# Two-layer cross-attention block: bulk loads moved behind the context's stores, and gate products, maxima and a low part reordered in the last stage

## What was changed

At the start SyncE issues the loads of x tiles 4 to 7 (256 KB each), of the v weights and of the q weights (two cuts of 1 MB each) later: v behind the stores of context groups 0 and 1, x tiles 4 and 5 behind group 2, the q weights and x tiles 6 and 7 behind group 3. The high copies (ScalarE), low parts (VectorE) and remaining low parts (GpSimd) of the q weights go behind tile 1 of k; before, they stood behind tile 0 of v (ScalarE, VectorE) and of k (GpSimd). In the last stage tile 0's gate products go ahead of its first turn; tile 7's go behind its `am` product, one half before and one half after the last `amT` turn. VectorE takes tile 0's maximum ahead of the low part of the context (`mc_lo`), and ScalarE runs one exponential of a single column ahead of the loop.

```diff
@@ -1158,6 +1158,13 @@
                     if i == KH - 1:
                         fill_done(mm, ("qm", b, m))
 
+            def gate_products(t, some):
+                if 0 in some:
+                    claim(pe, ("gate", t), A1)
+                for k in some:
+                    three(pe, banks[A1][:, :], both(actT_hi, actT_lo, slice(None), k, slice(t * P, (t + 1) * P)),
+                          both(wgT_hi, wgT_lo, slice(None), k, slice(None)), k == 0, False)
+
             for n in range(T + 2):
                 if n < T:
                     b = n // TB
@@ -1184,6 +1191,8 @@
                     fill_done(mm, ("amT", n - 2))
                 if 1 <= n <= T:
                     t = n - 1
+                    if t == 0:
+                        gate_products(t, range(KH))
                     pe.wait_ge(exp_done, t + 1)
                     for h in range(2):
                         acc = claim(pe, ("attnT", t, h), (W1, W0)[h])
@@ -1191,6 +1200,8 @@
                             m = 4 * h + k
                             mm = pe.transpose(acc[:, k * P:(k + 1) * P], attn[:, t % 2, m * P:(m + 1) * P], ident[:, :])
                         fill_done(mm, ("attnT", t, h))
+                if n == T + 1:
+                    gate_products(T - 1, range(KH // 2, KH))
                 if n >= 2:
                     t = n - 2
                     wait_emptied(pe, ("amT", t))
@@ -1209,10 +1220,8 @@
                     fill_done(mm, ("mctx", t))
                 if 1 <= n <= T:
                     t = n - 1
-                    acc = claim(pe, ("gate", t), A1)
-                    for k in range(KH):
-                        three(pe, acc[:, :], both(actT_hi, actT_lo, slice(None), k, slice(t * P, (t + 1) * P)),
-                              both(wgT_hi, wgT_lo, slice(None), k, slice(None)), k == 0, False)
+                    if 0 < t < T - 1:
+                        gate_products(t, range(KH))
                     pe.wait_ge(mc_ready, t // TB + 1)
                     acc = claim(pe, ("am", t), A0)
                     for m in range(MT):
@@ -1221,6 +1230,8 @@
                         mm = three(pe, acc[:, 0:C], both(attnT_hi, attnT_lo, slice(None), m, slice(None)),
                                    both(mc_hi, mc_lo, slice(None), m, slice(None)), m == 0, m == MT - 1)
                     fill_done(mm, ("am", t))
+                    if t == T - 1:
+                        gate_products(t, range(KH // 2))
                 if n == TB - 2:
                     for g in range(TB):
                         turn_context_pair(1, g)
@@ -1323,7 +1334,7 @@
                     staged_hi(("rotT", *ROTATED[ROTATED.index((c, t)) - 2]))
                 if c == "k" and 1 <= t < T - 2:
                     act_hi(("actT", "in", t + 2), t + 2)
-                if c == "v" and t == 0:
+                if (c, t) == ("k", 1):
 
                     wait_used(act, ("cv", B * MT // 2 - 2), ("cv", B * MT // 2 - 1))
                     wait_filled(act, ("kT", B * M // L - 1, KC - 1))
@@ -1535,6 +1546,8 @@
                 act.activation(mc_hi[:, :, :], mc_raw[:, :, :], ACT.Copy).then_inc(mc_hi_done, 1)
 
             context_hi(0)
+
+            act.activation(eq_tmp[:, 0:1], minus_half[:, :], ACT.Exp)
             for n in range(T + 2):
                 if n >= 2:
                     hi_part(("amT", n - 2), amT_hi[:, :, :], lambda a: tiles(a, KC))
@@ -1693,8 +1706,6 @@
                 with dve.Else():
                     free_skipped(dve, ("qkv", c, t, 1))
                 if c == "v":
-                    if t == 0:
-                        first_low("q")
                     continue
                 if m == 0:
                     dve.wait_ge(rot_ready, 16 * TB)
@@ -1709,6 +1720,8 @@
                 dve.tensor_tensor(by_cos[:, m % 2, :], by_cos[:, m % 2, :], by_sin[:, m % 2, :], ALU.add).then_inc(rotated, 1)
                 if m >= 2:
                     staged_lo(("rotT", *ROTATED[m - 2]))
+                if (c, t) == ("k", 1):
+                    first_low("q")
                 if c == "k" and 1 <= t < T - 2:
                     act_lo(("actT", "in", t + 2), t + 2)
             def parts_of_maxima(kind, u):
@@ -1920,7 +1933,6 @@
                 dve.wait_ge(mc_hi_done, b + 1)
                 dve.tensor_tensor(mc_lo[:, :, :], mc_raw[:, :, :], mc_hi[:, :, :].bitcast(F32), ALU.subtract).then_inc(mc_ready, 1)
 
-            context_lo(0)
             dve.wait_ge(w_row_in, 80)
             for n in range(T + 3):
                 if 2 <= n < T + 2:
@@ -1932,6 +1944,8 @@
                                            ALU.max, negate=True))
                     dve.tensor_scalar(den[:, 0, n:n + 1], row_max[:, n % 2, 0, 0:1], float(1.0 / np.sqrt(H)), None, ALU.mult)\
                        .then_inc(nmax_done, 1)
+                    if n == 0:
+                        context_lo(0)
                 if 1 <= n <= T:
                     for h in range(2):
                         lo_part(("attnT", n - 1, h), attnT_lo[:, 4 * h:4 * h + 4, :], attnT_hi[:, 4 * h:4 * h + 4, :],
@@ -2067,7 +2081,7 @@
                 nsin = rot[:, t % TB, 2 * hd:3 * hd].unsqueeze(1).to_broadcast([P, NH, hd])
                 pool.tensor_tensor(b4[:, :, 0, :], m4[:, :, 1, :], nsin, ALU.mult)
                 pool.tensor_tensor(b4[:, :, 1, :], m4[:, :, 0, :], sin, ALU.mult).then_inc(by_sin_done, 1)
-                if c == "k" and t == 0:
+                if (c, t) == ("k", 1):
                     wait_weights(pool, "q", KH)
                     take_rest("q", range(KH, 2 * KH))
                 elif t == 3 and c == "q":
@@ -2155,10 +2169,6 @@
             load_x(3)
             load_k(0)
             load_k(1)
-            for t in range(TB, T):
-                load_x(t)
-            load_cut("v", 0)
-
             def store_staged(product, dst, view):
                 z = stage_no[product]
                 wait_emptied(sp, product)
@@ -2221,14 +2231,17 @@
                                  cv_tile[:, 2 * (u % 2):2 * (u % 2) + 2, :, :].rearrange("p u h d -> p u (h d)"))\
                       .then_inc(cv_out[u % 2], 16)
 
-                if n == 0:
-                    load_cut("v", 1)
-                elif n == 1:
-                    wait_used(sp, ("ctxT", 2), ("ctxT", 3))
+                if n < 2:
+                    load_cut("v", n)
+                elif n == 2:
+                    load_x(TB)
+                    load_x(TB + 1)
+                else:
+                    wait_used(sp, ("ctxT", B * MT // 2 - 2), ("ctxT", B * MT // 2 - 1))
                     load_cut("q", 0)
-                elif n == 2:
-                    wait_used(sp, ("ctxT", B * MT // 2 - 2), ("ctxT", B * MT // 2 - 1))
                     load_cut("q", 1)
+                    for t in range(TB + 2, T):
+                        load_x(t)
 
             def store_rotated(c, t):
                 d = {"k": k_scr, "q": q_scr}[c][:, :, t * P:(t + 1) * P].rearrange("a (k p) n -> a p k n", p=P)
```

## What the kernel has to compute

```python
# layer 0: self-attention, cross-attention to the context, gated feed-forward with two experts
x1 = rms_norm(x, w_in)
q, k, v = split(where(vm, x1 @ v_qkv, x1 @ l_qkv))      # vm: two neighbouring tokens of type 1
q, k = apply_rotary(q, k)
h = x + where(vm, sdpa(q, k, v, causal) @ v_dense, ... @ l_dense)
ck, cv = split(ctx @ ckv_w)
h = h + sdpa(rms_norm(h, w_cross) @ cq_w, ck, cv) @ cdense_w
h = h + where(vm, ffn_v(rms_norm(h, w_attn)), ffn_l(...))
# layer 1: one more attention to the context, with a gate
mp = ctx @ W_mem.T
attn = softmax(h @ mp.T / sqrt(512))
mctx = attn @ mp
gate = sigmoid(concat(h, mctx) @ W_gate.T + b_gate)
out = _rmsnorm(h + gate * mctx, norm_w)
```

## Where the time went without the edit

| what | value |
|---|---|
| time, median of 3 runs | 980.54 us (970.53 to 981.83) |
| profiled execution | 971.42 us, span 969.5 us |
| PE busy | 886.6 us (91%) |
| DVE / ACT / POOL busy | 524.6 us (54%) / 411.6 us (42%) / 177.0 us (18%) |
| share of the chain that ended last | PE 57%, DVE 7%, ACT 5%, issue 3% |
| granted TensorE clock, mean | 0.977 of full speed |

### Its profile

One profiled execution on the slowest core, in us unless ns is written; L12 is line 12 of the kernel. 1 busy time (PEld: TensorE's weight loads), 2 busy tenths in 40 slices (PEclk: granted clock), 3 DMA queues, 4 the chain that ended last, 5 costly groups with the idle time before them and its releaser, 6 DMA issues.

```text
span 969.5 us, 14263 instructions
## 1 busy us (share of the span) xinstructions
PE 886.6 (91%) x5195; PEld 630.0 (65%) x5195; DVE 524.6 (54%) x951; ACT 411.6 (42%) x812; POOL 177.0 (18%) x189
## 2 busy tenths in 40 slices
PE   6778999999999999998999899999999889999996
PEld 5656886555557744444444478888887787777774
DVE  5344546556634498898887163222222555635443
ACT  3352331445452227777777643131212344533331
POOL 2546433005232110005000024040202100000000
PEclk9979999799999999999999999999999999989998
DMA  9962486876452253665210230102020243010000
GB/s 326 309 205 88 131 260 166 209 183 163 124 131 55 73 113 76 137 136 117 56 36 3 81 117 6 51 1 98 1 97 1 99 147 89 6 38 11 22 23 33
DMA packets 90741, 97.44 MB, mean 101 GB/s; under 512 B 22936, under 2 KB 61668, under 8 KB 90660
## 3 DMA queue, kind: packets, MB, share of 16 engines
q1 hardware_dynamic: 88688, 93.74, 34.8%
q10 hardware_dynamic: 1844, 2.50, 0.9%
q0 software_dynamic: 128, 0.10, 0.0%
HBM read 70.76 MB, written 25.17 MB: 99 GB/s over the span
## 4 chain that ended last, share of the span: by engine, by line
PE 57%; DVE 7%; ACT 5%; issue 3%; DMA 0%; POOL 0%; SPq 0%; POOLq 0%; DVEq 0%; ACTq 0%
PE acc L983 6%; PE pair L676 6%; PE pair L677 6%; PE pair L678 6%; PE acc L676 6%; PE acc L678 6%; PE acc L677 5%; PE work L966 4%; PE pair L955 3%; ACT cprobs L1429 2%; PE acc L966 2%; PE acc L861 1%; DVE row_max L1785 1%; DVE row_max L1931 1%; DMA q_cross<-rows_out 0%
## 5 line engine op out<-in xcount | busy, mean ns | idle before, releaser
L1785 DVE TENSOR_REDUCE row_max<-pair 128x1 f32<-128x1024 f32 x128 | 152.3, 1219 | 18.7 <-PE pair L955 14.8
L1429 ACT ACTIVATE cprobs<-work 128x512 f32<-128x512 f32 x174 | 98.6, 599 | 30.9 <-PE work L966 30.0
L676 PE MATMUL pair<-actT_hi,ff_hi 128*128 128x512 f32 (+3 forms) x264 | 94.6, 359 | 5.0 <-issue 3.2
L677 PE MATMUL pair<-actT_lo,ff_hi 128*128 128x512 f32 (+3 forms) x264 | 94.3, 357 | 0.0
L678 PE MATMUL pair<-actT_hi,ff_lo 128*128 128x512 f32 (+3 forms) x264 | 94.2, 357 | 0.0
L1501 ACT ACTIVATE silu_t<-pair 128x512 f32<-128x512 f32 (+3 forms) x33 | 17.3, 526 | 142.9 <-PE pair L678 142.8
L955 PE MATMUL pair<-k_cross,q_cross 48*128 48x512 f32 x256 | 76.2, 462 | 2.0 <-DVE row_max L1785 1.7
L1381 ACT ACTIVATE probs<-pair 128x512 f32<-128x512 f32 (+3 forms) x128 | 49.4, 437 | 63.8 <-PE pair L849 60.2
L1890 DVE TENSOR_TENSOR hid_t<-pair,silu_t 128x512 f32<-128x512 f32 (+3 forms) x33 | 19.8, 601 | 99.8 <-ACT silu_t L1501 99.8
L966 PE MATMUL work<-q_cross,k_cross 50*128 50x512 f32 x174 | 69.2, 439 | 1.7 <-ACT cprobs L1429 0.9
L983 PE MATMUL acc<-cprobs,v_cross 128*32 128x256 f32 x1024 | 69.4, 389 | 0.8 <-ACT cprobs L1429 0.8
(11 more groups left out here) (337 smaller groups left out, 2027.1 us busy)
## 6 DMA issues: line engine op xcount, KB each, us to landing
q_self<-q_scr SPq DMA_DIRECT2D x48, 128.0 KB, 3.1
k_self<-k_scr SPq DMA_DIRECT2D x48, 128.0 KB, 3.3
cv_scr<-cv_tile SPq DMA_DIRECT2D x8, 512.0 KB, 9.2
v_scr<-v_tile SPq DMA_DIRECT2D x8, 512.0 KB, 4.0
v_self<-v_scr SPq DMA_DIRECT2D x16, 256.0 KB, 4.0
k_cross<-ck_scr SPq DMA_DIRECT2D x32, 128.0 KB, 2.8
v_cross<-cv_scr SPq DMA_DIRECT2D x16, 256.0 KB, 4.0
q_cross<-cq_scr SPq DMA_DIRECT2D x32, 128.0 KB, 3.8
```

Of the source, the lines that this page charges most:

```text
L676: pe.matmul(acc, s_hi, m_hi, start=first, stop=False)
L677: pe.matmul(acc, s_hi, m_lo, start=False, stop=False)
L1429: free(act.activation(cross_prob(u, m, h), acc[:, :], ACT.Exp, scale=scale), ("cross", "T", u, m, h))
L1785: free(dve.tensor_reduce(row_max[:, u % 2, j, i:i + 1], acc[:, :, :].rearrange("p a b -> p (a b)"), AX, ALU.max, negate=True), product)
```

## A guess before measuring

The prediction took full DMA engines to bound the first 60 us and a chain through TensorE what follows. Savings of 5 + 4.7 + 3, about 13 us of 980.5, gave 967 us, range 955 to 977.

## Timing with the edit

Faster: a run takes 0.96% less time than it did.

The changed kernel takes 964.69 us (median of 20 runs, 960.84 to 974.98), the kernel before 977.83 us (20 runs, 970.53 to 992.63). The ratio is 0.9904, 95% interval 0.988 to 0.9929, that is 9.4 us saved (6.9 to 11.7); it compares undisturbed runs alone and is not the ratio of the two medians, which lie 13.1 us apart. The profiled execution's span fell from 969.5 to 961.1 us, by 8.4 us.

What follows compares the result with a forecast made beforehand.

Steps and rivals of the forecast that it cites:

- 5 us at the start: First 60 us: key stores come earlier because 2 MB leave the queue ahead of them; 5 us saved, all carried on.
- 4.7 us at the first tile of the last stage: Last stage, from end of scores to `am`: 9.7 us shrinks to about 5 us through early exponential and gate products in the gap.
- 3 us at its last tile: End of last stage: gate products fill both gaps of the last turn; G product some 2 us earlier, at a better clock.
- The lead: Start: the 5.5 us gained ahead of the first stores should stay, since later rounds carry as many bytes as before.
- The first round: Ahead of the first key stores: 2 MB (four x tiles, one cut of v) taken away, 5.5 us at 365 GB/s.
- The wait that the prediction called the last: First stage: the key stage's wait for its own stores, held until 49.6 us, with the first k products behind it.
- The moved q work: First stage: TensorE waits some 3 us for q's low parts; in return tile 1's rotation wait of 3.23 us goes.
- The way to slower: Start: late q weights hold up ScalarE and stall TensorE about 11 us, a store round; 984 us, chance of slower 0.02.

## Afterwards

### Why the prediction was right on the time and wrong on the start

The prediction was 967 us, 13 us less than before, from three terms: 5 us at the start, 4.7 us at the first tile of the last stage, 3 us at its last tile. The measured 964.69 us lies in its range and the direction is right, but the first term was put at about twice its size. That the two medians lie 13.1 us apart, as predicted, is luck: by the ratio of the runs the gain is 9.4 us.

**The main cause of the measured gain is the last stage.** From its first score product to the end of the span it took 128.18 us before and 119.42 us after, 8.76 us less, of 8.4 us that the span lost; against a second trace of the old last stage (125.55 us) it is 6.1 us less. With the last stage changed alone the kernel took 967.9 us against 974.93 us (ratio 0.9928, 0.9893 to 0.9964); with the start changed alone 975.96 us (ratio 1.0007, 0.997 to 1.0043).

**The step that failed: "5 us saved at the start, all carried on".** The lead was there, and half of it was lost one round later.

- *The first round came out as predicted.* The prediction took 2 MB away ahead of the key stores and divided by the 365 GB/s of the full DMA engines: 5.5 us. The first key stage of the second column group began at 23.7 us on the mean of the five traces with late loads (those behind the context's stores; 23.48 to 23.91) and at 29.4 us in the three with the loads in their old order (28.03 to 30.29): 5.7 us earlier.
- *The lead did not stay.* The prediction let it stay because later rounds carry as many bytes as before. At the third column group it was 2.9 us (36.7 against 39.7 us), at the fourth 2.9 us, and the first k product began at 49.0 us on the mean (48.21 to 49.92) against 51.9 us (51.07 to 52.48): 2.9 us, not 5.5. (The wait that the prediction called the last, ahead of 49.60 us, is the last one that the first k product stands behind; one of 2.04 us follows it, ahead of 52.24 us.) The first key stages of the second and third group, before and then in the changed kernel:

```profile
28.03 0.60 ACT L1235 ACTIVATE stage_hi<-acc 128x512 fp32r<-128x512 f32 x1 [5.09 <-DMA ck_scr<-stage_lo]
...
38.75 0.60 ACT L1235 ACTIVATE stage_hi<-acc 128x512 fp32r<-128x512 f32 x1 [3.47 <-DMA ck_scr<-stage_lo]
```

```profile
23.91 0.60 ACT L1246 ACTIVATE stage_hi<-acc 128x512 fp32r<-128x512 f32 x1 [0.79 <-PE acc L678]
...
37.25 0.60 ACT L1246 ACTIVATE stage_hi<-acc 128x512 fp32r<-128x512 f32 x1 [5.23 <-DMA ck_scr<-stage_lo]
```

  In the changed kernel the second group no longer waits for a store, but the third waits longer. What stands between them in the queue came no earlier: SyncE issued the first value stores at 21.5 to 22.3 us with late loads and at 21.9 to 22.3 us in the old order, and the v load behind them at 23.9 to 25.2 and 23.6 to 25.1 us. So the second group's key stores, at 26.27 us in the changed kernel (29.38 before), now come close behind these 2 MB. Meanwhile the DMA engines were not full: between 20 and 30 us they moved 244 GB/s instead of 365, 1.2 MB less.

```profile
20.00:22.00 2.00, 2.00 (x19) 2.00 (x19) 1.59 (x3) 0.00 (x0) 0.75 (x2) 1.00 0.53 182
22.00:24.00 2.00, 2.00 (x12) 1.70 (x11) 2.00 (x4) 1.18 (x3) 0.00 (x0) 1.00 0.52 150
```

  These are windows of the changed kernel (the last two figures are DMA share and GB/s; before, 1.06 and 389, then 1.04 and 384). The waits of SyncE, 15 to 70 us, in the changed kernel and then in the kernel before (engine, line, waited for: us in total, times, longest us):

```profile
SPq L2175 <- DVE stage_lo L1596: 12.2, 5, 4.6
SPq L2230 <- DVE cv_tile L1666: 5.2, 5, 2.2
```

```profile
SPq L2165 <- DVE stage_lo L1583: 16.1, 7, 3.3
SPq L2220 <- DVE cv_tile L1653: 3.7, 5, 1.2
```

  SyncE waited for its stores' data in both, and longer in all before; but before, bulk loads already in the queue kept the DMA engines full meanwhile, and now there are none. The Trainium skill, "DMA: Bandwidth & Descriptors", section "Anatomy of one DMA — SWDGE (gpsimd) path", says of transfers issued by GpSimd that a semaphore wait is taken by the issuing sequencer ahead of dispatch and the DMA engines only consume their queues; the trace agrees for SyncE's queue, with the 12.2 us that SyncE stood ahead of its key stores. That the lead was lost because the value stores and the v load were not issued earlier is read from the traces; no run moved them.
- *The moved q work is about a draw, as predicted.* The prediction had about 3 us of new wait for q's low parts against 3.23 us of rotation wait that goes away. The new wait is 3.2 to 3.9 us in the five traces with the moved work, and it comes from the place of that work behind k of tile 1 in the engines' orders: with the loads in their old order and only the work moved it was 3.27 us. From the first v product to k of tile 2 TensorE took 21.1 to 21.4 us with the q work in its old place (three traces, early and late loads) and 22.6 to 22.8 us with it moved (five traces), 1.4 us more; but to k of tile 3 it took 31.8 to 32.7 and 32.4 to 32.6 us, 0.4 us more on the mean. Part of the 1.4 us is the clock, which both orders pay at different places. Behind the new wait most of the first q products of the changed kernel run at half clock:

```profile
75.45 0.63 PE L676 MATMUL acc<-w_hi_q,actT_hi 128*128 128x512 f32 x1
75.87 0.63 PE L677 MATMUL acc<-w_lo_q,actT_hi 128*128 128x512 f32 x1
```

  They start 0.42 us apart there, against 0.23 us for the same products of the kernel before; there, the k products of tile 2, behind the rotation wait, start 0.42 us apart (82.03 and 82.45 us).
- *What is left of the start.* The first v product came 2.4 us earlier with late loads (58.4 against 60.8 us on the mean), the first product of the self-attention 2.4 us (155.3 against 157.7 us: 153.58 to 156.49 in the five traces with late loads, 156.64 to 158.50 in the three without). So the start is worth some 2.4 us, half of its term, though not in every pair of traces: between the kernel before and the changed one it was 0.15 us. The time with the start alone allows it (3 us less to 4 us more) but does not show it.

**The first tile of the last stage: right in size, with one remedy too many.** Predicted 4.7 us, measured 4.94 us (15.32 to 10.38 us from the first score product to the first `am` product), and 3.8 us against the second trace of the old stage (14.15 us). Some 2.0 us of it are the clock: tile 0's twelve gate products took 4.82 us before, most of them at half clock behind the wait for the exponential, and 2.80 us after (847.16 to 849.96). The prediction took the early exponential (with the maximum ahead of the context's low part) and the gate products in the gap as one whole. They are two remedies for the same gap: with the early exponential and the gate products left behind the turn it is 9.48 us, with the gate products in the gap and the late exponential 11.13 us, with both 10.38 us. Once the exponential is early, moving the gate products costs 0.9 us, since they no longer cover the wait for the first low part (1.07 us ahead of the `am` product).

The table load that left the way lasts 1.28 us in both traces. The Trainium skill, "ScalarE: Activation LUTs", section "What ACT_TABLE_LOAD costs", has about 1283 ns for it, and the trace agrees; the drain of about 1380 ns that the page adds for every switch of set does not show here: in the kernel before the exponential began at 848.94 us, right behind the load that started at 847.65 us after 3.73 us of idle; in the changed kernel the load began at 844.30 us, right behind an activation that ran from 842.38 us for 1.91 us, and the one-column exponential followed at 845.60 us.

**The last tile: right in size.** Predicted: the G product some 2 us earlier and 3 us in all; measured 2.4 to 3.9 us. From the G product of tile 6 to that of tile 7 TensorE took 11.05 us before (947.45 to 958.50) and 8.72 us after (942.92 to 951.64), 2.33 us less. From there to the end of the span it was 11.00 us before and 9.46 us after, because the old G and `mctx` products ran at half clock. In the trace with the old last stage and the new start they did not, and that distance was 9.54 us: all but 0.1 of these 1.5 us are not gained in every execution.

**The way to slower** that the prediction named, ScalarE held up by late q weights for a store round of 11 us, did not come: in the changed kernel ScalarE waited for no q load, and with the q work in its old place and late loads it waited 1.12 us for the first cut and 0.4 us for the second.

### What to carry to other kernels

Bytes taken off a full queue bring the next entry forward by about bytes over rate, here 5.7 us for 2 MB. Whether that lead lasts depends on every entry of the following round: here the value stores, issued at 22.33 us against 22.16 us before, came no earlier, the DMA engines moved 244 GB/s instead of 365 meanwhile, and half of the lead was gone one round later. So follow a lead through each round, and past the place where each order pays for its clock: the same reordering looked 1.4 us worse at one product and 0.4 us worse at another 10 us on. Two remedies for one gap do not add; each should be priced with the other in place, and the later one may cost. To judge small edits in a kernel whose times scatter by 1%, measure between two events of the same stage: the distance from the first score product to the first `am` product agreed within 0.02 us in all four traces with the whole new last stage. It is no safeguard where the clock falls inside the stage: the two traces of the old one gave 15.32 and 14.15 us.

### What the runs showed of the hardware

The scatter of the times comes largely from a stretch that nobody edited. Windows of 450 to 500 us (span, busy us with instructions of PE, PEld, DVE, ACT and POOL, then granted clock, DMA share, GB/s), in the changed kernel and in the one with tile 0's gate products moved back:

```profile
450.00:500.00 50.00, 45.66 (x397) 21.61 (x394) 43.55 (x56) 36.16 (x74) 12.12 (x5) 0.97 0.28 66
```

```profile
450.00:500.00 50.00, 46.67 (x355) 22.08 (x355) 39.26 (x50) 33.13 (x67) 10.23 (x5) 0.83 0.26 65
```

The same code got 0.97 of the full clock in one and 0.83 in the other, with 397 and 355 matmuls in the 50 us, and the last stage began at 841.68 and 851.02 us. All eight traces fall in two groups: with 0.97 to 1.00 in this window the last stage began at 840.60 to 843.19 us (four traces), with 0.83 at 848.50 to 851.89 us (four). Among the 20 runs of the changed kernel those with a mean clock of 0.984 to 0.985 took 960.8 to 963.9 us, those with 0.965 to 0.966 took 973.5 to 975.0 us. Why the clock falls there in some executions was not tried.

Between 20 and 22 us the DMA share was 0.53 to 0.61 (182 to 222 GB/s) in the five traces with late loads, where SyncE had issued nothing but four key stores since the last load of the k weights, and 1.05 to 1.06 (386 to 389 GB/s) in the three with bulk loads queued as well. Why key stores leave the share near a half was not tried.
